# TensorE's building loop reads one packed word per step instead of three tables

**Profiler page.** One profiled execution on the slowest core, in us unless ns is written; L12 is line 12 of the kernel. 1 busy time (PEld: TensorE's weight loads), 2 busy tenths in 40 slices (PEclk: granted clock), 3 DMA queues, 4 the chain that ended last, 5 costly groups with the idle time before them and its releaser, 6 DMA issues.

```text
span 15583.4 us, 278381 instructions
## 1 busy us (share of the span) xinstructions
PE 11255.6 (72%) x60408; PEld 6377.3 (41%) x60409; DVE 6103.9 (39%) x28509; ACT 3526.9 (23%) x9549; POOL 4597.2 (30%) x4343
## 2 busy tenths in 40 slices
PE   2444444444699976677677677777669999999999
PEld 2222222222222235555555555555554444444443
DVE  6667666766444424333333333333330000000000
ACT  0333333333222202222222222222210000000000
POOL 2000000000000006888888888888800000000000
PEclk7665665665699988999999999999959999999999
DMA  2222222222211152333333333333359989899888
GB/s 92 88 87 87 87 87 91 87 87 87 84 67 71 71 240 36 41 41 41 41 41 41 41 42 41 42 41 41 41 51 345 342 332 341 322 349 342 331 339 305
DMA packets 1120442, 2096.49 MB, mean 135 GB/s; under 512 B 372941, under 2 KB 982880, under 8 KB 1012496
## 3 DMA queue, kind: packets, MB, share of 16 engines
q1 hardware_dynamic: 823736, 1913.57, 34.9%
q0 software_dynamic: 295904, 174.34, 10.9%
HBM read 1630.27 MB, written 457.23 MB: 134 GB/s over the span
## 4 chain that ended last, share of the span: by engine, by line
PE 45%; issue 25%; POOL 14%; DVE 10%; ACT 2%; DMA 1%; DVEq 1%; SPq 1%; POOLq 0%; another core or an unknown queue 0%; ACTq 0%
PE ps L1465 14%; POOL G L488 7%; PE ps L1470 7%; PE ps L1127 7%; POOL reverse L811 5%; DVE hots L1790 3%; PE ps L1182 2%; PE ps L1173 2%; DVE hots L1788 2%; DVE hots L1789 2%; DVE weighed L1864 1%; PE ps L1407 1%; ACT expo L860 1%; DMA reverse<-SD,sidx 1%; PE ps L1268 1%
## 5 line engine op out<-in xcount | busy, mean ns | idle before, releaser
L1127 PE MATMUL ps<-hots 128*128 128x392 f16 x4859 | 1698.6, 453 | 2003.8 <-issue 1751.6
L811 POOL DMA_INDIRECT reverse<-SD,sidx x1660 | 2653.7, 1599 | 389.5 <-issue 380.5
L1465 PE MATMUL ps<-chunk,feat 128*128 128x512 f16 (+1 forms) x10192 | 2279.0, 375 | 14.4 <-DVE feat L2136 13.5
L841 ACT ACTIVATE stagebuf<-ps 128x392 f32 x3248 | 1447.3, 504 | 2288.9 <-PE ps L1130 2234.2
L488 POOL DMA_INDIRECT G<-h_table,idx x1660 | 1652.5, 995 | 493.0 <-issue 484.4
L1127 PEld LDWEIGHTS ps<-hots 128*128 128x128 f16 x4859 | 640.9, 132 | 2779.3 <-issue 2699.8
L1990 DVE TENSOR_TENSOR acc<-acc,ps 128x132 f32 x1660 | 485.4, 292 | 3147.1 <-PE ps L1331 3049.5
L1328 PE MATMUL ps<-MS,OH 128*128 128x128 f32 x3320 | 779.0, 318 | 1263.7 <-issue 791.1
L1788 DVE TENSOR_SCALAR hots<-count_lo,key_lo 128x128 f16<-128x128 f16 x4859 | 1196.0, 246 | 1127.4 <-PE ps L1130 1127.4
L1465 PEld LDWEIGHTS ps<-chunk,feat 128*128 128x128 bf16 x10192 | 943.1, 98 | 1342.7 <-issue 349.5
L1790 DVE TENSOR_SCALAR hots<-count_hi,key_hi 128x294 f16<-128x294 f16 x4859 | 1410.9, 290 | 0.0
(11 more groups left out here) (413 smaller groups left out, 15175.6 us busy)
## 6 DMA issues: line engine op xcount, KB each, us to landing
chunk<-adj SPq DMA_DIRECT2D x720, 1792.0 KB, 9.0
adj<-stagebuf SPq DMA_DIRECT2D x406, 784.0 KB, 5.3
chunkA<-adj SPq DMA_DIRECT2D x48, 1792.0 KB, 6.7
chunk<-adj SPq DMA_DIRECT2D x60, 1232.0 KB, 6.4
G<-in_edge SPq DMA_DIRECT2D x1660, 32.0 KB
G<-h_table,idx POOLq DMA_INDIRECT x1660
reverse<-SD,sidx POOLq DMA_INDIRECT x1660
reverse<-acc SPq DMA_DIRECT2D x4, 3225.0 KB, 20.0
```

The costliest lines, as they stand in the source:

```text
L811: nc.gpsimd.indirect_dma_start(reverse[j % R], bass.IndirectOffsetOnAxis(sidx[:, j:j + 1], 0), SD[:, j % R, :], None, compute_op=ALU.add). ...
L841: nc.scalar.activation(stagebuf[:, bass.ds(held["word"][j] >> ENDBITS, SLEN)].rearrange("p (x c) -> p x c", c=BLK)[:, :, 0:2], bank[j % 8] ...
L1127: nc.tensor.matmul(ps[:, bass.ds(held["to"][j % STEPW], 2 * COMBS)], hots[:, j % BRING, 0:P], hots[:, j % BRING, P:P + 2 * COMBS], start=F ...
L1465: nc.tensor.matmul(bank[k % 2][:, 0:cols], feat[0][:, hi, 0:2, :].rearrange("p a d -> p (a d)"), columns(chunk4, i % DRING, m, cols), star ...
```

**Old kernel.**

| what | value |
| --- | --- |
| time, median of 3 | 15553.18 us |
| the profiled execution's own time | 15585.08 us |
| its span | 15583.4 us |
| PE busy | 11255.6 us, 72% |
| DVE busy | 6103.9 us, 39% |
| ACT busy | 3526.9 us, 23% |
| granted TensorE clock, mean | 0.86 |

**Computes.**

```python
x = x + _L0_gnn_ref(h, edge_index, ...)      # attention over edges, softmax by destination
x = x + _L1_gnn_ref(h, ..., src, dst)        # agg = segment_sum(h[src], dst)
x = x + _L2_gnn_ref(h, edge_attr_64, ..., src, dst)
x = x + _L3_gnn_ref(h, ..., src, dst, edge_type_4)   # 4 steps: segment_sum(msgs[etypes, src], dst), GRU
```

**Change tried.** The three tables of the steps become one. Word by word: bits 0 to 8 and bits 15 and up are the count of evictions (low and high part), bits 9 to 11 the bank a step adds to, bits 12 to 14 the bank it clears. TensorE loads 16 words at the head of the loop instead of 4 + 16 + 16, and takes each apart by shifts and masks in its registers. VectorE packs the words, once, with ten small operations in place of one. The transposing and storing of three row groups stays as it was; the third group holds zeros.

```diff
             def count(k, j, it):
                 if j == 0:
-                    held["free"] = words(0, k + BATCH - 1, 16 // BATCH, BATCH, VW + 8)
-                if j % STEPW == 0:
-                    held["to"], held["clear"] = words(32, k, STEPW, 1, 7 * 512), words(64, k, STEPW, 1, 7 * 512)
+                    held["step"] = words(32, k, STEPW, 1, (1 << 24) - 1)
                 if j % BATCH == 0:
                     pe.wait_ge(hot_made, min(k + BATCH, BSTEPS) if known(k) else k + BATCH)
-                    pe.wait_ge(evicted, held["free"][j // BATCH] & 4095)
-                nc.tensor.matmul(ps[:, bass.ds(held["to"][j % STEPW], 2 * COMBS)], hots[:, j % BRING, 0:P],
+                    word = held["step"][j + BATCH - 1]
+                    pe.wait_ge(evicted, (word & 511) + (word >> 15 << 9 & 4095 - 511))
+                nc.tensor.matmul(ps[:, bass.ds(held["step"][j] & 7 * 512, 2 * COMBS)], hots[:, j % BRING, 0:P],
                                  hots[:, j % BRING, P:P + 2 * COMBS],
                                  start=False, stop=True, skip_group_check=True)
-                nc.tensor.matmul(ps[:, bass.ds(held["clear"][j % STEPW], 1)], zero16[:, :], zero16[:, 0:1],
+                nc.tensor.matmul(ps[:, bass.ds(held["step"][j] >> 3 & 7 * 512, 1)], zero16[:, :], zero16[:, 0:1],
                                  start=True, stop=True, skip_group_check=True).then_inc(step_done, 1)
...
-            copy_(tabcols[:, 2 * BC:3 * BC], i1).then_inc(tab_cols, 1)
+            link(nc.vector.memset(tabcols[:, 2 * BC:3 * BC], 0.0))
+            link(copy_(f0, i1))
+            link(both_(out=tabcols[:, BC:2 * BC], in0=f0, scalar=8.0, in1=tabcols[:, BC:2 * BC], op0=ALU.mult, op1=ALU.add))
...
+            both_(out=tabcols[:, BC:2 * BC], in0=f0, scalar=64.0, in1=tabcols[:, BC:2 * BC], op0=ALU.mult, op1=ALU.add)\
+                .then_inc(tab_cols, 1)
```

More of the change, by code:

```diff
@@ L1677, in _ @@
             link(scalar_(i1, i0, 7, 9, ALU.bitwise_and, ALU.arith_shift_left))
-            copy_(tabcols[:, 2 * BC:3 * BC], i1).then_inc(tab_cols, 1)
+            link(nc.vector.memset(tabcols[:, 2 * BC:3 * BC], 0.0))
+            link(copy_(f0, i1))
+            link(both_(out=tabcols[:, BC:2 * BC], in0=f0, scalar=8.0, in1=tabcols[:, BC:2 * BC], op0=ALU.mult, op1=ALU.add))
+            link(scalar_(f0, tabcols[:, 0:BC], 1.0, None, ALU.mult))
+            link(copy_(i0, f0))
+            link(scalar_(i0, i0, 511, None, ALU.bitwise_and))
+            link(copy_(f4, i0))
+            link(tensor_(f0, f0, f4, ALU.subtract))
+            link(tensor_(tabcols[:, BC:2 * BC], tabcols[:, BC:2 * BC], f4, ALU.add))
+            both_(out=tabcols[:, BC:2 * BC], in0=f0, scalar=64.0, in1=tabcols[:, BC:2 * BC], op0=ALU.mult, op1=ALU.add)\
+                .then_inc(tab_cols, 1)
             for c in range(CG):
```

**Outcome.** Change in run time: +1.3%.

The changed kernel took 15762.05 us (median of 4, 15747.35 to 15772.26) against 15557.34 us before, measured in the same rounds: a ratio of 1.013, 95% interval 1.0115 to 1.0145. It is slower by 205 us, outside the range of the prediction and on the other side.

The account below looks back on a forecast made before the run. The prediction took the building stage to be bound by VectorE's wait for each turn's first product, delayed by TensorE's word reading: 15553 - 640 (fewer words) + 150 (register operations) = about 15070 us, 8 times in 10 between 14770 and 15460 us.

Parts of the forecast that it names:

- the wait of VectorE for the first product of a turn: Building stage, once per 16-step turn: about 3.7 us, the product being late because TensorE's sequencer is reading 36 words.
- The saving at the head: Start of each building turn: reading 16 words instead of 36 saves 2.1 us a turn, 640 us in all.
- The up to 3 us in some turns: Gaps beyond some 4 us of reading: perhaps fetching the loop's own instructions, which the change doesn't shorten.
- The step that failed: Building loop: 64 more register operations a turn, mostly hidden behind products, cost an estimated 0.5 us a turn, 150 us.
- 0.53 us a step of VectorE: Building loop: VectorE's time for a step, against 0.36 us for TensorE, so most added register operations hide.
- VectorE's packing: Ten packing operations on VectorE, said to cost a few microseconds once.
- The rival that the forecast named: Building loop: sequencer binds a step above 0.66 us, or turns fetch longer; 1 us a turn lost gives 15860 us.
- the whole slower side: Whole kernel: the chance that the change makes it slower, 0.12, against 0.83 for faster and 0.05 for within 0.2%.

**Why the prediction was wrong.**

The main cause: taking the packed words apart puts three register operations into each step, and TensorE's sequencer, which carries them out itself between the products that it issues, then needs 0.52 us a step where the products need 0.355 us at the low clock of the stage. With those three operations alone added to the kernel before, it took 16353 us instead of 15576, with 0.52 us a step. With two of the three taken out of the changed kernel (and with them the second product's own address), it took 14773 us instead of 15762, with 0.355 us a step. Per turn of the 16-step loop, the change saved 3.0 us of idle time at the head, lost 2.8 us in the steps, and lost 0.8 us more at the heads of the other three groups of four (1.7 us of idle time there instead of 0.8). That is 0.6 us a turn on balance, some 185 of the 205 us over 304 turns. It also ended a hiding place: before, part of TensorE's time was covered by VectorE's work, and now the turn is TensorE's own time from end to end.

Point by point:

- That the stage is bound by the wait of VectorE for the first product of a turn, and that reading the words makes that product late, held. With one load of 16 words and the second product's address taken out of the kernel before, it went from 15576 to 14881 us.
- The saving at the head was forecast as 2.1 us a turn, 640 us. Idle time at the heads fell by 3.0 us, from 5.7 to 2.7 us, and with the operations nearly gone the whole kernel gained 2.6 us a turn, 804 us. The term was too small, since it counted words. Each load lasted at least 1.0 to 1.3 us, with 4 words or with 16, and two of the three loads went: 4.9 us of loads a turn became 1.6 us. With a load of 4 words added to the changed kernel, the smallest gap at the head grew by 0.8 us. By the Trainium skill, "DMA: Bandwidth & Descriptors", section "Latency and other measured facts", a `tensor_load` has a floor of about 600 ns. No load here was that short: the shortest took 0.99 us.
- The up to 3 us in some turns that the prediction gave to something else, perhaps the fetching of the loop's own instructions, stand inside the loads: most took 1.0 to 1.8 us, some 2 to 3.9 us, and the branch at the end of a turn took 0.21 us each time.
- The step that failed: "A step takes TensorE 0.36 us ... and VectorE 0.53 us, so most of them hide behind products". The forecast took the products' pace for the sequencer's and gave the added operations 0.5 us a turn, 150 us. The three operations a step alone, added to the kernel before, cost 2.6 us a turn, 776 us; in the changed kernel the steps and the groups' heads took 3.6 us more a turn than before. The count was not the trouble: the prediction had 64 more operations a turn, the trace has 58 more instructions of the sequencer. Their pace was. Each of the three lets the next instruction start only 0.1 us later. The trace of the kernel before had a sign of it, which the prediction's rows did not show: at the high clock its steps came 0.23 us apart, which bounds the issue of a step without operations, and the 0.36 us was the pace of the products at the low clock, not of a clock of 0.6, the mean of both. One operation fits under the 0.355 us of the products, three don't. The Trainium skill, "Perfetto Trace Analysis", section "Sequencer Loop", says that a sequencer reads instruction after instruction, pushes those of the engine into a queue and starts executing control instructions itself. The pitch of 0.52 us with the products unchanged agrees with that.
- That 0.53 us a step of VectorE would still cover a sequencer that slow failed as well. It holds for the steps alone, but TensorE must also fit its 2.7 us at the head of the turn and 0.56 us at three groups into the same turn, so it needs 12.8 us where VectorE is busy for 8.5 to 8.8.
- VectorE's packing was rightly put at next to nothing: the first product of the building started at 332 us before and at 329 us after.
- The rival that the forecast named, a step bound by the sequencer, was the mechanism, but it was set to bite only above 0.66 us a step, and the whole slower side was given 12 chances in 100.

Open: why a load now and then lasts 2 to 3.9 us instead of 1.1, in all six kernels. No run changed anything that would tell.

**What to carry to other kernels.**

A sequencer's time is a budget of its own: before trading loads for register arithmetic, add up for one turn the loads at its head, every register operation and the issue of the instructions, and compare that sum with the turn of the engine that paces it, not one step with one step. Look in the trace for the closest pitch at which the engine ever issued such a step, as it bounds the issue from above; what lies between that and the present pitch is all that can hide. Count loads rather than words: here a load of 16 words took about as long as one of 4. Pack words only as far as one operation takes them apart (with one mask a step the pitch stayed at the products' own 0.355 us here), or merge two loads into one and leave the words whole, which no run here tried.

**What the runs showed of the hardware.**

- A register operation on TensorE's sequencer takes about 0.1 us from its start to the start of the next instruction, though its own record is only 0.03 to 0.04 us long. Three a step raised the pitch from 0.23 us at best to 0.52 us. With one a step the pitch stayed at the 0.355 us of the products.
- A register load took TensorE 1.0 to 1.3 us at least, for 4 words as for 16, and now and then 2 to 3.9 us. With a load of 4 words more, the smallest head gap was 3.07 us instead of 2.21 us. With three loads instead of two, and three operations a step in both kernels, it was 4.69 us instead of 3.07 us.
- The granted clock went with the pace of the issue here, between the levels of 1.2 and 2.4 GHz. It was 0.61 on average with no operations in a step, when some groups ran at the high level, 0.57 with one, and 0.50, the low level throughout, with three.
- A gap put down to another engine can be the sequencer's own. In the changed kernel 0.54 us at the head of each further group of four were labelled as VectorE's tiles, which had been ready for 2.4 us or more. They fell to 0.20 us when three instructions of the sequencer left the group's head.
